# Copying the fields once into every tenth column of the factors' buffer, and transposing the next unit's rows last in a half unit from unit 9 on

## The chip, the cores and the metric

The kernel runs on one core of a Trainium2 chip. The metric is the device time of one execution in microseconds (us). A core has a matrix engine (TensorE; PE in the profile, and PEld for its weight loads), a vector engine (VectorE, DVE), an activation engine (ScalarE, ACT), GpSimd (POOL), and a queue for transfers (SyncE, SP). Each engine works through its own list of instructions in order and waits on semaphores that others raise. SBUF is the working memory (128 partitions), PSUM the memory that matrix products are written to; a PSUM bank holds 512 f32 columns.

## The reference

A recommendation tower for 512 samples. Each sample gathers 32 rows ("fields") of 64 numbers from 32 tables. Two layers of pairwise products follow, and a small network:

```python
e = jnp.stack([tbl_0[ids[:, 0]], ..., tbl_31[ids[:, 31]]], axis=1)        # 512 x 32 x 64
def _cin_layer(X, prev_x, W, b):
    x_i = jnp.einsum('bmd,bhd->bmhd', X, prev_x).reshape(bsz, m * h, d)
    return jnp.einsum('oc,bcd->bod', W, x_i) + b[None, :, None]
prev_x = X
for W, b in ((W0, b0), (W1, b1)):          # W0: 128 x (32*32), W1: 128 x (32*128)
    x_i = _cin_layer(X, prev_x, W, b)
    cin_outs.append(x_i.sum(axis=2))
    prev_x = x_i
h = jnp.concatenate([z, dense_ctx], axis=1)                               # 512 x 272
h = jnp.maximum(h @ W_top1 + b_top1, 0.0)                                 # 512
h = jnp.maximum(h @ W_top2 + b_top2, 0.0)                                 # 256
y = h @ W_top3
```

Only the sums over the 64 numbers of a field are wanted. So for each sample the kernel forms a table T: for each of the 32 fields, its inner product (over the 64 numbers) with 76 products of two fields or single fields and a column of ones. The weights of both layers, multiplied out once at the start, are then applied to T.

## The kernel before

The 512 samples are cut into 16 **units** of 32 samples (`UNIT`, `ALL`), and a unit into two **half units** g = 0, 1 of 16 samples. A half unit goes through these steps:

- POOL gathers its rows with four indirect DMAs (L626), 128 in all, in order, into one of four slots of `rows`.
- `transpose_rows` (L183) on PE turns them (two matrix instructions, four records in the trace) into a PSUM bank, XT[g].
- `act_xx` (L266) on ACT copies that bank, 128 x 256 f32, into `xx`; `act_gram` (L273) copies the same columns from `xx` into every sample's part of `prod`, in runs of 8.
- `products` (L281) on DVE makes five TENSOR_TENSOR instructions, a *set*: fields in PSUM times fields in `xx`, into `prod`. They cover 512 (OUTER), 256 (INNER), 256 (SQUARE), 128 (NEXT) and 1024 (the far pairs, the last line) columns: 2176 together. NEXT reads every second field (step `[2, 4]`) on both sides.
- `t_group`, twice (`t_half`, L236), on PE: inner products of the 32 fields (the stationary operand, from `xx`) with 154 columns of `prod` (the moving operand), on eight parts of the array, 64 records of matmul and of weight load for a half unit. It waits for `gram_ready` and `prod_ready`.
- `copy_t` (L240) on ACT (three of every four pairs of copies) and DVE copies T from PSUM to `t_sb`.
- `pack` (L425) on SP moves half of the far columns by DMA, and `contract` (L437) on PE applies the weights to T for a block of two units (b), in four parts. `copy_acc`, `sum_z`, `copy_z` finish the block; `l1`, `l2`, `l3` are the network.

Nothing schedules this at run time: the order on each engine is written out by hand at the end of `build`, as one function for each engine. For units 2 to 11 it is a loop (L666 on PE, L770 on ACT, L885 on DVE), and after it the rest is listed call by call. In the loop, PE does for half unit (u, g): transpose the rows of (u+1, g), `t_half(u, g)`, one part of `contract`. Only in unit 11 (`EVEN - 1`) the transposition comes after `t_half`. ACT does the two field copies of (u+1, g), then the copies of T of (u, g). DVE does its copy of T of (u, g), then the set of (u+1, g). A half unit is named (u, g) below. `copy_pairs` (L343), in the start-up, is an ACT copy of 424 columns whose single f32 words land 128 words apart.

## Time and profile before

| what | value |
| --- | --- |
| median of 3 runs | 196.04 us (195.92 to 197.17) |
| span of the profiled execution, first to last instruction | 194.2 us (the profile gives no other time of its own for it) |
| mean granted TensorE clock | 0.991 of full speed |
| busy: PE, PEld, ACT, DVE, POOL | 181.0, 157.7, 144.9, 137.3, 123.8 us |
| ACT copies of fields, L271 and L279, 32 of each | 12.3 and 14.0 us |
| sets on DVE, L288, 160 instructions | 85.7 us by the page's busy time, which counts overlap once |

Busy time says how full an engine is, not whether it decides the end: the profile's other views (stretches of time, waits, the chain of work that ended last, the timeline) say that. The profiled span is 1.84 us shorter than the median run; what lies around the span is the same for both kernels, as far as the profile can say.

### The profile page before, as it was taken

The page shows a single profiled execution, that of the slowest core. Times are in us where ns is not written, and L with a number is a line of the kernel's source. Part 1 is how long each engine was busy: PE and PEld are TensorE (multiplying, and loading weights), DVE is VectorE, ACT ScalarE, POOL GpSimd, SP SyncE. Part 2 cuts the span into 40 slices and gives each one's busy share as a digit, 9 for nine tenths or more (in the row PEclk, how much of TensorE's full clock was granted, in tenths as well). Part 3 has the DMA queues.
Part 4 walks back from the last instruction along what each step waited for, and adds up shares of the span by engine and source line. Part 5 has one row for each costly group of instructions (what it writes and reads, how often), then busy time and mean ns, then how long its engine had stood idle before and what let it go on. Part 6 is the DMA issues. An engine that isn't in the chain of part 4 may idle for free.

```text
span 194.2 us, 8803 instructions
## 1 busy us (share of the span) xinstructions
PE 181.0 (93%) x3815; PEld 157.7 (81%) x3815; DVE 137.3 (71%) x307; ACT 144.9 (75%) x349; POOL 123.8 (64%) x134
## 2 busy tenths in 40 slices
PE   6999999869669959999999999989999999999985
PEld 6999999749557738878898877868888879889984
DVE  2007799994499999999996499977765796693100
ACT  2499977549848997899868879979677797776333
POOL 3777787877777777777777777777777777000000
PEclk9999999999999997999999999999999999999999
DMA  6991111111123334427211411331141114010100
GB/s 182 311 339 33 27 29 24 29 25 30 27 51 64 84 83 75 118 54 177 50 30 30 81 30 30 50 58 30 32 83 32 30 32 75 17 23 14 29 3 0
DMA packets 16520, 12.26 MB, mean 63 GB/s; under 512 B 12513, under 2 KB 12897, under 8 KB 16482
## 3 DMA queue, kind: packets, MB, share of 16 engines
q1 hardware_dynamic: 12242, 7.44, 15.1%
q0 software_dynamic: 4096, 4.20, 11.2%
q8 instruction: 30, 0.49, 1.1%
q10 hardware_dynamic: 144, 0.07, 0.1%
q14 instruction: 8, 0.07, 0.1%
HBM read 9.59 MB, written 0.00 MB: 49 GB/s over the span
## 4 chain that ended last, share of the span: by engine, by line
POOL 47%; PE 31%; issue 16%; DMA 3%; ACT 2%; DVE 0%; ACTq 0%
POOL rows L626 47%; PE psum L458 13%; PE psum L220 7%; PE psum L545 3%; PE psum L527 3%; DMA rows<-table,idx 2%; PE psum L480 2%; PE psum L516 2%; PE psum L190 1%; DMA t_sb<-ids 1%; ACT t_sb L261 1%; PE psum L562 1%; DVE acc_sb L465 0%; ACT acc_sb L731 0%; ACT xx L271 0%
## 5 line engine op out<-in xcount | busy, mean ns | idle before, releaser
L626 POOL DMA_INDIRECT rows<-table,idx x128 | 123.1, 962 | 40.8 <-issue 38.7
L288 DVE TENSOR_TENSOR prod<-psum,xx 128x256 f32<-128x256 f32 (+3 forms) x160 | 85.7, 603 | 22.2 <-ACT xx L271 12.0
L261 ACT ACTIVATE t_sb<-psum 64x308 f32<-64x308 f32 (+1 forms) x180 | 76.4, 425 | 10.2 <-PE psum L205 3.9
L458 PE MATMUL psum<-coef,t_sb 128*64 128x128 f32 (+1 forms) x954 | 53.7, 275 | 0.0
L458 PEld LDWEIGHTS psum<-coef,t_sb 128*64 128x64 f32 (+1 forms) x954 | 47.4, 131 | 4.3 <-issue 4.1
L220 PE MATMUL psum<-prod,xx 64*32 64x154 f32 x1920 | 42.4, 300 | 2.0 <-ACT coef L731 0.9
L257 DVE COPY t_sb<-psum 64x308 f32<-64x308 f32 x64 | 30.8, 481 | 10.8 <-PE psum L220 9.5
L220 PEld LDWEIGHTS psum<-prod,xx 64*32 64x32 f32 x1920 | 30.7, 107 | 9.4 <-issue 5.9
L271 ACT ACTIVATE xx<-psum 128x256 f32<-128x256 f32 x32 | 12.3, 386 | 11.0 <-PE psum L190 10.6
L190 PE MATMUL psum<-ident,rows 128*128 128x128 f32 x64 | 13.6, 295 | 3.1 <-DVE prod L288 2.0
L358 DVE TENSOR_TENSOR t_sb<-t_sb,coef 128x64 f32<-128x64 f32 (+8 forms) x63 | 15.8, 321 | 0.2
L347 ACT ACTIVATE t_sb<-psum 128x424 f32<-128x424 f32 x16 | 12.0, 930 | 5.1 <-PE psum L318 5.1
L279 ACT ACTIVATE prod<-xx 128x256 f32<-128x256 f32 x32 | 14.0, 438 | 1.0
L353 ACT ACTIVATE coef<-psum 128x384 f32<-128x384 f32 (+1 forms) x24 | 12.1, 523 | 3.6 <-PE psum L339 1.8
L190 PEld LDWEIGHTS psum<-ident,rows 128*128 128x128 f32 x64 | 7.2, 145 | 7.3 <-issue 5.5
L318 PE MATMUL psum<-t_sb,w_sb 128*128 128x212 f32 x64 | 12.5, 356 | 0.0
L318 PEld LDWEIGHTS psum<-t_sb,w_sb 128*128 128x128 f32 x64 | 12.1, 202 | 0.1
L329 PE MATMUL psum<-t_sb,w_sb 128*128 128x192 f32 x64 | 11.1, 326 | 0.0
L458 PE MATMUL psum<-w0g_sb,t_sb 128*64 128x128 f32 (+1 forms) x144 | 9.2, 283 | 1.3 <-DVE t_sb L257 1.3
L329 PEld LDWEIGHTS psum<-t_sb,w_sb 128*128 128x128 f32 x64 | 10.3, 190 | 0.0
L458 PEld LDWEIGHTS psum<-w0g_sb,t_sb 128*64 128x64 f32 (+1 forms) x144 | 7.0, 134 | 3.6 <-issue 1.9
L527 PE MATMUL psum<-w_sb 128*128 128x128 f32 x64 | 9.3, 275 | 0.0
(39 smaller groups left out, 120.9 us busy)
## 6 DMA issues: line engine op xcount, KB each, us to landing
rows<-table,idx POOLq DMA_INDIRECT x128, 2.7
t_sb<-t_sb SPq DMA_DIRECT2D x28, 64.0 KB
w_sb<-w1t SPq DMA_DIRECT2D x3, 512.0 KB, 6.9
t_sb<-w0x SPq DMA_DIRECT2D x1, 768.0 KB, 10.3
w0g_sb<-w0g SPq DMA_DIRECT2D x1, 512.0 KB, 9.2
w_sb<-top SPq DMA_DIRECT2D x2, 256.0 KB
w_sb<-top SPq DMA_DIRECT2D x1, 512.0 KB
w_sb<-w1t SPq DMA_DIRECT2D x1, 384.0 KB, 4.7
```

Source lines behind the costliest of these rows:

```text
L190: last = pe.matmul(bank(XT[g], 128 * t, 128), rows[:, c:c + 2 * D], ident[:, :], is_transpose=True, start=True, stop=True)
L220: last = pe.matmul(bank(TG + 2 * (v % 2) + r, 2 * n * COLS, 2 * COLS, 32 * (2 * i + k), M), xx[u % 2][D * r:D * (r + 1), x:x + M], p[D * r ...
L257: last = copy(dst, src)
L261: copy_t(act, lambda o, i: act.activation(o, i, ACT.Copy), 0, u, v)
L279: act.activation(dst, src, ACT.Copy).then_inc(gram_ready, 1)
L288: return dve.tensor_tensor(at(p, col, out), at(psum, XT[g] * BANK + a, first), at(x, x0 + b, second), ALU.mult)
L318: last = pe.matmul(bank(w_bank(n), (x - x0) * 4 * VCOLS, 4 * VCOLS), w1_sb[:, x * O:(x + 1) * O], at(t_sb, w0p_at + x // HALF * 4 * VCOLS, ...
L329: last = pe.matmul(bank(w_bank(n), (x - x0) * NEAR_X, NEAR_X), w1_sb[:, x * O:(x + 1) * O], at(t_sb, w0x_at + x // QUART * NEAR_X, [[1, NE ...
L358: return dve.tensor_tensor(at(t_sb, dst, dims), at(t_sb, dst, dims), at(cross, src, src_dims), ALU.add)
L458: return pe.matmul(bank(ACC, half * O, O, j, width), t_sb[:, c:c + width], w, start=i < places, stop=i >= n - places, tile_position=(0, j))
L527: last = pe.matmul(l1_out(c, j), w1_sb[:, w:w + 128], w1_sb[:, z:z + CHUNK], start=False, stop=(n == 1))
L626: pool.indirect_dma_start(rows[:, c:c + D], None, table[:, :], bass.IndirectOffsetOnAxis(ap=idx[:, g:g + 1], axis=0))\
```

## The change

The buffer `xx` and the second copy go. One ACT copy writes each field from PSUM straight into `prod`, one field to every tenth column (`STEP`); a quarter sample takes 80 columns (`PITCH`) in place of 77, and the products are laid around the fields: the far pairs on every second column, written in two halves with a step of 4 words, OUTER and INNER with a step of 2, SQUARE and NEXT in runs. DVE reads its second operand, and PE its stationary operand, at a step of ten words. The PSUM side of all this, the number of instructions on PE, DVE, POOL and SP, and the bytes of the DMAs stay as they are. `gram_ready` goes. From unit 9 (`LATE`) on to unit 11, PE transposes the next rows at the end of the half unit, and ACT copies its fields after the copies of T.

```diff
+STEP = 10
+PITCH = STEP * GRAM
+AT_FAR, AT_FIELD, AT_OUTER, AT_INNER, AT_SQUARE, AT_NEXT, AT_ONE = 0, 1, 3, 43, 63, 72, 76
...
-        prod = [sb(f"prod{n}", SUB // 2 * 4 * COLS) for n in range(4)]
-        xx = [sb(f"xx{n}", SUB * M) for n in range(2)]
+        prod = [sb(f"prod{n}", SUB // 2 * 4 * PITCH) for n in range(4)]
...
+        def fields_of(p, j, r):
+
+            return at(p, 4 * j * PITCH + AT_FIELD, [[STEP, M]], D * r, D)
+
...
         def wide_group(pe, u, v):
...
                             last = pe.matmul(bank(TG + 2 * (v % 2) + r, 2 * n * COLS, 2 * COLS, 32 * (2 * i + k), M),
-                                             xx[u % 2][D * r:D * (r + 1), x:x + M],
-                                             p[D * r:D * (r + 1), y + 2 * k * COLS:y + 2 * (k + 1) * COLS],
+                                             fields_of(p, j, r),
+                                             at(p, (4 * j + 2 * k) * PITCH, [[PITCH, 2], [1, COLS]], D * r, D),
                                              start=True, stop=True)
...
             if v % 2 == 0:
-                pe.wait_ge(gram_ready, 2 * u + v // 2 + 1)
+                pe.wait_ge(fields_ready, 2 * u + v // 2 + 1)
...
-        def act_xx(act, u, g):
+        def copy_fields(act, u, g):
...
-            x0 = g * SUB // 2 * M
-            act.activation(xx[u % 2][:, x0:x0 + SUB // 2 * M], bank(XT[g], 0, SUB // 2 * M), ACT.Copy).then_inc(xx_ready, 1)
-
-        def act_gram(act, u, g):
...
-            src = at(xx[u % 2], g * SUB // 2 * M, [[GRAM, 2 * SUB], [1, GRAM]])
-            dst = at(prod[2 * (u % 2) + g], PAIRS, [[COLS, 2 * SUB], [1, GRAM]])
-            act.activation(dst, src, ACT.Copy).then_inc(gram_ready, 1)
+            act.activation(at(prod[2 * (u % 2) + g], AT_FIELD, [[STEP, SUB // 2 * M]]), bank(XT[g], 0, SUB // 2 * M), ACT.Copy)\
+                .then_inc(fields_ready, 1)
...
             def pairs(col, out, first, a, second, b):
-                return dve.tensor_tensor(at(p, col, out), at(psum, XT[g] * BANK + a, first), at(x, x0 + b, second), ALU.mult)
+                return dve.tensor_tensor(at(p, col, out), at(psum, XT[g] * BANK + a, first),
+                                         at(p, AT_FIELD + b * STEP, [[STEP * d, n] for d, n in second]), ALU.mult)
...
-            pairs(NEAR, [[COLS, 2 * SUB], [1, 2 * FAR]], [[HALF, SUB], [1, QUART], [0, QUART]], 0,
+            pairs(AT_FAR, [[PITCH, 2 * SUB], [2, 2], [4, FAR]], [[HALF, SUB], [1, QUART], [0, QUART]], 0,
                   [[HALF, SUB], [0, QUART], [1, QUART]], QUART).then_inc(prod_ready, 1)
...
-        EVEN = 12
+        EVEN, LATE = 12, 9
...
-                    if u < EVEN - 1:
+                    if u < LATE:
                         transpose_rows(pe, u + 1, g)
                     t_half(pe, u, g)
-                    if u == EVEN - 1:
-                        transpose_rows(pe, u + 1, g)
                     if b > 0:
                         contract(pe, b, 2 * (u % 2) + g)
                     if g == 0 and top_step(u, 7) is not None:
                         l1(pe, top_step(u, 7))
+                    if u >= LATE:
+                        transpose_rows(pe, u + 1, g)
...
```

On PE, units 9 and 10 (L190 and L191 transpose, L220 is `t_half`, L458 and L453 `contract`), before:

```order
L190 MATMUL psum<-ident,rows 128x128 x2
L220 MATMUL psum<-prod,xx 32x154 x32
L458 MATMUL psum<-coef,t_sb 64x128 x12
L190 MATMUL psum<-ident,rows 128x128 x2
L220 MATMUL psum<-prod,xx 32x154 x32
L458 MATMUL psum<-coef,t_sb 64x128 x16
L190 MATMUL psum<-ident,rows 128x128 x2
L220 MATMUL psum<-prod,xx 32x154 x32
L458 MATMUL psum<-w0g_sb,t_sb 64x128 x8
L458 MATMUL psum<-coef,t_sb 64x128 x13
L190 MATMUL psum<-ident,rows 128x128 x2
```

and with the change:

```order
L220 MATMUL psum<-prod 32x154 x32
L453 MATMUL psum<-coef,t_sb 64x128 x12
L191 MATMUL psum<-ident,rows 128x128 x2
L220 MATMUL psum<-prod 32x154 x32
L453 MATMUL psum<-coef,t_sb 64x128 x16
L191 MATMUL psum<-ident,rows 128x128 x2
L220 MATMUL psum<-prod 32x154 x32
L453 MATMUL psum<-w0g_sb,t_sb 64x128 x8
L453 MATMUL psum<-coef,t_sb 64x128 x13
L191 MATMUL psum<-ident,rows 128x128 x2
L220 MATMUL psum<-prod 32x154 x32
L453 MATMUL psum<-coef,t_sb 64x128 x12
```

Each transposition has moved behind one `t_half` and one part of `contract`: that of (11, 1), the last row of the first fence, now comes after the last row of the second.

On ACT, the end of unit 8 and units 9 and 10 (L271 and L279 are the two field copies, L270 the one copy, L261 copies of T, L731 and L726 `copy_acc`), before:

```order
L489 ACTIVATE w_sb<-psum,cin_bias 128x64 x2
L271 ACTIVATE xx<-psum 128x256
L279 ACTIVATE prod<-xx 128x32x8
L261 ACTIVATE t_sb<-psum 64x77x4 x6
L271 ACTIVATE xx<-psum 128x256
L279 ACTIVATE prod<-xx 128x32x8
L261 ACTIVATE t_sb<-psum 64x77x4 x6
L731 ACTIVATE acc_sb<-psum 128x256
```

and with the change:

```order
L484 ACTIVATE w_sb<-psum,cin_bias 128x64 x2
L261 ACTIVATE t_sb<-psum 64x77x4 x6
L270 ACTIVATE prod<-psum 128x256
L261 ACTIVATE t_sb<-psum 64x77x4 x6
L270 ACTIVATE prod<-psum 128x256
L726 ACTIVATE acc_sb<-psum 128x256
```

Two field copies have become one, and it stands behind the six copies of T.

## Rows read from the trace of the kernel before

**Rows 1.** The page's first part: busy time of each engine.
```profile
PE 181.0 (93%) x3815; PEld 157.7 (81%) x3815; DVE 137.3 (71%) x307; ACT 144.9 (75%) x349; POOL 123.8 (64%) x134
```

**Rows 2.** Stretches: from:to, length, busy time of PE, PEld, DVE, ACT, POOL; clock.
```profile
60.00:70.00 10.00, 9.95 (x287) 7.81 (x279) 9.77 (x18) 9.58 (x25) 7.56 (x9) 1.00 0.23 58
128.00:178.00 50.00, 49.48 (x1232) 42.97 (x1235) 34.50 (x66) 38.47 (x100) 28.33 (x30) 1.00 0.21 38
```

**Rows 3.** Timeline of DVE: start, length, line, operation, tiles, columns, count.
```profile
55.73 5.27 DVE L288 TENSOR_TENSOR prod<-psum,xx 128x512 f32<-128x512 f32 x10
...
91.95 2.68 DVE L288 TENSOR_TENSOR prod<-psum,xx 128x512 f32<-128x512 f32 x5
...
94.67 0.97 DVE L257 COPY t_sb<-psum 64x308 f32<-64x308 f32 x2
...
95.67 2.68 DVE L288 TENSOR_TENSOR prod<-psum,xx 128x512 f32<-128x512 f32 x5
...
126.60 2.68 DVE L288 TENSOR_TENSOR prod<-psum,xx 128x512 f32<-128x512 f32 x5
```

**Rows 4.** Timeline of DVE where it stood idle: in brackets, how long and for whom.
```profile
103.94 0.98 DVE L257 COPY t_sb<-psum 64x308 f32<-64x308 f32 x2 [1.87 <-PE psum L220]
...
110.34 0.98 DVE L257 COPY t_sb<-psum 64x308 f32<-64x308 f32 x2 [2.72 <-PE psum L220]
```

**Rows 5.** Groups by line and shape: count | busy us, mean ns of one | idle before.
```profile
L288 DVE TENSOR_TENSOR prod<-psum,xx 128x1024 f32<-128x1024 f32 x32 | 38.8, 1213 | 0.0
...
L279 ACT ACTIVATE prod<-xx 128x256 f32<-128x256 f32 x32 | 14.0, 438 | 1.0
...
L271 ACT ACTIVATE xx<-psum 128x256 f32<-128x256 f32 x32 | 12.3, 386 | 11.0 <-PE psum L190 10.6
...
L347 ACT ACTIVATE t_sb<-psum 128x424 f32<-128x424 f32 x16 | 12.0, 930 | 5.1 <-PE psum L318 5.1
...
L288 DVE TENSOR_TENSOR prod<-psum,xx 128x128 f32<-128x128 f32 x32 | 9.0, 281 | 0.0
...
L731 ACT ACTIVATE coef<-psum 128x512 f32<-128x512 f32 x10 | 5.3, 600 | 0.3 <-PE psum L410 0.2
```

**Rows 6.** The same view: weight loads of 32 and of 128 columns.
```profile
L220 PEld LDWEIGHTS psum<-prod,xx 64*32 64x32 f32 x1920 | 30.7, 107 | 9.4 <-issue 5.9 <-ACT coef L731 1.2 <-ACT t_sb L261 1.0
...
L480 PEld LDWEIGHTS psum<-stack,acc_sb 128*128 128x128 f32 x36 | 4.7, 190 | 2.6 <-issue 1.1 <-DVE acc_sb L465 0.8 <-ACT acc_sb L731 0.7
```

**Rows 7.** Timeline of ACT in the start-up.
```profile
14.11 0.42 ACT L271 ACTIVATE xx<-psum 128x256 f32<-128x256 f32 x1
...
14.89 5.32 ACT L347 ACTIVATE t_sb<-psum 128x424 f32<-128x424 f32 x7
```

**Rows 8.** Timeline of DVE in the start-up.
```profile
20.53 2.68 DVE L288 TENSOR_TENSOR prod<-psum,xx 128x512 f32<-128x512 f32 x5 [2.32 <-ACT xx L271]
```

**Rows 9.** Chain of waits, 120 to 160 us: start, length, engine, tile, line.
```profile
124.44 3.61 DMA rows<-table,idx
```

**Rows 10.** Timeline of PE in units 10, 11 and 13.
```profile
125.48 1.69 PE L458 MATMUL psum<-coef,t_sb 128*64 128x128 f32 x26
128.09 0.44 PE L190 MATMUL psum<-ident,rows 128*128 128x128 f32 x2 [0.92 <-DMA rows<-table,idx]
...
131.81 1.29 PE L220 MATMUL psum<-prod,xx 64*32 64x154 f32 x64
...
157.02 0.66 PE L480 MATMUL psum<-stack,acc_sb 128*128 128x64 f32 x4 [0.43 <-ACT acc_sb L731]
```

**Rows 11.** Timeline of PE: last transposition, and the last half unit.
```profile
170.13 0.44 PE L190 MATMUL psum<-ident,rows 128*128 128x128 f32 x2
...
177.23 1.29 PE L220 MATMUL psum<-prod,xx 64*32 64x154 f32 x64
```

**Rows 12.** The gathers' line: duration min/median/max in ns, first and last start.
```profile
L626 POOL DMA_INDIRECT rows<-table,idx x128: 940/944/1607, 3.5 to 164.4; - x128
```

**Rows 13.** The page's part on DMAs: median us from issue to landing.
```profile
rows<-table,idx POOLq DMA_INDIRECT x128, 2.7
```

More of the change, by code:

```diff
@@ L131, in build @@
         xt_done = sem("xt_done")
-        xx_ready = sem("xx_ready")
-        gram_ready = sem("gram_ready")
+        fields_ready = sem("fields_ready")
         prod_ready = sem("prod_ready")
@@ L185, in transpose_rows @@
             pe.wait_ge(gathered[u % UNITS][g], 16 * TILES // 2 * (u // UNITS + 1))
-            for ready in (xx_ready, prod_ready):
+            for ready in (fields_ready, prod_ready):
                 wait(pe, ready, 2 * (u - 1) + g + 1)
@@ L192, in transpose_rows @@
             last.then_inc(xt_done, 1)
+        def fields_of(p, j, r):
+            return at(p, 4 * j * PITCH + AT_FIELD, [[STEP, M]], D * r, D)
         def narrow_group(pe, u, v):
[L196 to L197 removed]
+            p = prod[2 * (u % 2) + v // 2]
             for n in range(GROUP // 2):
                 j = GROUP // 2 * (v % 2) + n
[L200 removed]
                 for k in range(2):
                     for e in range(2):
[L203 removed]
+                        y = (4 * j + 2 * k + e) * PITCH
                         for r in range(2):
                             last = pe.matmul(bank(TG + 2 * (v % 2) + r, n * COLS, COLS, 32 * (2 * e + k), M),
[L206 to L207 removed]
+                                             fields_of(p, j, r), p[D * r:D * (r + 1), y:y + COLS], start=True, stop=True)
             return last
         def wide_group(pe, u, v):
[L212 to L213 removed]
+            p = prod[2 * (u % 2) + v // 2]
             for n in range(2):
@@ L293, in products @@
                   [[QUART, 2 * SUB], [4, 2], [0, 2], [1, 2]], 2)
-            pairs(SQUARE, [[COLS, 2 * SUB], [1, QUART]], [[QUART, 2 * SUB], [1, QUART]], 0,
-                  [[QUART, 2 * SUB], [1, QUART]], 0)
-            pairs(NEXT, [[COLS, 2 * SUB], [1, 4]], [[QUART, 2 * SUB], [2, 4]], 0, [[QUART, 2 * SUB], [2, 4]], 1)
-            pairs(NEAR, [[COLS, 2 * SUB], [1, 2 * FAR]], [[HALF, SUB], [1, QUART], [0, QUART]], 0,
+            pairs(AT_SQUARE, [[PITCH, 2 * SUB], [1, QUART]], [[1, 2 * SUB * QUART]], 0, [[1, 2 * SUB * QUART]], 0)
@@ L298, in products @@
+            pairs(AT_NEXT, [[PITCH, 2 * SUB], [1, 4]], [[QUART, 2 * SUB], [2, 4]], 0, [[QUART, 2 * SUB], [2, 4]], 1)
+            pairs(AT_FAR, [[PITCH, 2 * SUB], [2, 2], [4, FAR]], [[HALF, SUB], [1, QUART], [0, QUART]], 0,
                   [[HALF, SUB], [0, QUART], [1, QUART]], QUART).then_inc(prod_ready, 1)
@@ L422, in build @@
         PARTS = (0, 13, 25, NEAR + 1, VCOLS)
-        T_COL = [*range(NEAR), COLS - 1, *range(NEAR, NEAR + FAR)]
+        T_COL = [AT_OUTER + STEP * a + 2 * b for a in range(4) for b in range(4)]
+        T_COL += [AT_INNER + STEP * m + 2 * n for m in range(2) for n in range(4)]
+        T_COL += [AT_SQUARE + n for n in range(QUART)] + [AT_NEXT + n for n in range(4)] + [AT_ONE]
+        T_COL += [AT_FAR + 4 * n for n in range(FAR)]
         def pack(sp, b):
@@ L431, in pack @@
                 for k in range(2):
-                    dims = [[CHUNK, FAR], [1, units * UNIT]]
-                    c, p = t_at(u) + NEAR * CHUNK, 2 * M * e + HALF * (1 - k)
+                    dims = [[4 * CHUNK, FAR], [1, units * UNIT]]
+                    c, p = t_at(u) + AT_FAR * CHUNK, 2 * M * e + HALF * (1 - k)
                     sp.dma_start(at(t_sb, c, dims, p + M * (1 - k), HALF),
-                                 at(t_sb, c + FAR * CHUNK, dims, p + M * k, HALF)).then_inc(packed[b], 16)
+                                 at(t_sb, c + 2 * CHUNK, dims, p + M * k, HALF)).then_inc(packed[b], 16)
         def contract(pe, b, part):
@@ L762, in fields_in @@
             def fields_in(u, g):
[L763 to L766 removed]
+                copy_fields(act, u, g)
+            copy_fields(act, 2, 1)
             copies(1, 0)
[L768 removed]
             copies(1, 1)
@@ L773, in _ @@
                 for g in range(2):
-                    if u < EVEN - 1:
+                    if u < LATE:
                         fields_in(u + 1, g)
-                        copies(u, g)
-                    else:
-                        copies(u, g)
-                        fields_in(u + 1, g)
+                    copies(u, g)
                     if g == 0 and top_step(u, 7) is not None:
                         l1_relu(act, top_step(u, 7))
+                    if u >= LATE:
+                        fields_in(u + 1, g)
                     if g == 1 and top_step(u, 7) is not None:
@@ L833, in _ @@
             for n in range(8):
-                last = dve.memset(at(prod[n // 2], COLS * (1 + SUB * (n % 2)) - 1, [[COLS, SUB]]), 1.0)
+                last = dve.memset(at(prod[n // 2], PITCH * SUB * (n % 2) + AT_ONE, [[PITCH, SUB]]), 1.0)
             last.then_inc(fills_ready, 1)
```

37 lines of the change are left out of this document (9 added, 28 removed).

## The prediction

> **What bounds the kernel now.** I read the busy times first, then stretches, then the timeline of the fullest engine, and the chain of waits last. PE looks like the bound over the whole run [rows 1]; the stretches say when that is true. From 60 to 70 us three engines are full at once: PE 9.95, DVE 9.77 and ACT 9.58 of 10 us. From 128 to 178 PE is busy for 49.48 of 50 us, while DVE and ACT fall to 69% and 77% [rows 2].
>
> In the first stretch DVE sets the pace. Its timeline is back to back: a set of 2.68 us, two copies of T of 0.97 together, the next set 3.72 us after the one before [rows 3]. It stands idle for 4.6 us in two gaps between 102 and 111, where PE is held up by the network's layers [rows 4]. Everything in this stretch that makes a set longer is paid in full, beyond those 4.6 us of cover; what makes ACT shorter is worth little as long as DVE has no gap.
>
> In the second stretch PE has its next work ready nearly always, so the end moves by PE's own work and its rare waits. Two of these touch the change: 0.92 us before the transposition of (11, 1), and 0.43 us before a `sum_z` that waits for ACT's `copy_acc` [rows 10]. The chain of waits shows what the first waited for: the last gather of (11, 1) landed 3.61 us after 124.44 [rows 9].
>
> **The change, part by part.**
>
> *One ACT copy in place of two.* The two take 386 and 438 ns; the first reads 256 columns and writes them side by side [rows 5]. The price of writing single words apart has one row of this engine: `copy_pairs`, 424 columns in 930 ns. Copies of 256 and 512 columns (386 and 600 ns) give 0.836 ns a column and 172 fixed, so `copy_pairs` pays (930 - 172) / 424 = 1.79 ns, 0.95 more [rows 5]. A step of 128 words is far from ten, but it is ACT's only one, and I take it: 172 + 256 x 1.79 = 630 ns for the new copy. Bounds: 386 and 630. So ACT has 0.19 us less a half unit (0.44 at the other bound). In the start-up, from the first field copy to the next `copy_pairs` is 0.78 us [rows 7], which becomes 0.59 with 630 in place of 386 + 438; but the second copy, on which DVE waits 2.32 us [rows 8], ends 0.24 later: +0.05 in all, from which DVE runs on without a gap. With the other bound it would be -0.4. In the stretch from 60 us DVE hides the rest. Before the `sum_z` that waits 0.43 us, ACT's queue holds one pair of field copies: -0.19.
>
> *DVE's second operand at a step of ten words, and its results at steps of 2 and 4.* This decides the case, and no row shows it. The nearest row of DVE is NEXT: it reads every second word, 128 columns in 281 ns. The far pairs, read and written in runs, take 1213 for 1024, so a column costs (1213 - 281) / 896 = 1.04 ns and the fixed part is 148: NEXT lies on the line of work in runs, and a step of two costs nothing [rows 5]. The other end is ACT's 0.95 ns a column. On all 2176 columns that would be 2.07 us on a set of 2.68; on the far results alone, the only ones with a step of 4, 0.97. I take nothing: same engine, same operand, and 10 is nearer to 2 than to 128. Both ends go into the range; a gain is excluded, since the sets already run at one column each 1.04 ns.
>
> The Trainium skill speaks against this choice. "Vector Engine (DVE) Microarchitecture Reference", section "5.2 Measured stream behaviour on trn2", says that a port keeps its full rate only over runs of two or more neighbouring words, and lists 1.73 ns against 1.054 when one source hops at every element. NEXT, at 281 ns, does not bear that out for a step of two. "SBUF — State Buffer", section "Door 1: The DMA port swizzle", gives a milder rule, two accesses to each 16-byte line; NEXT agrees with that one, ACT's 930 ns too, and ten words would pay by it. As an estimate from the first page's 1.73, a set would grow by 1.47 us and the kernel would take about 222.
>
> *PE's stationary operand at a step of ten words, its moving operand in two runs of 77.* No row has such a load. Loads of 32 and 128 columns take 107 and 190 ns, 0.865 ns a column [rows 6]. If that grew in ACT's ratio (1.79 / 0.836 = 2.14), a load would take 32 ns more. 1920 loads of 107 ns make 205 us inside 30.7 us of busy time [rows 6], so nearly seven run at a time; on each of eight parts of the array eight follow one another in a half unit: 0.25 us. It counts where PE binds, in the eleven half units from 128 us on: +2.8. I take nothing, with 0 and +2.8 as ends. A longer chain, all 64 in turn, is excluded by the overlap.
>
> *The wait on `gram_ready`* goes without effect: the set, which takes 2.68 us, ends after a copy of 0.44 that starts with it.
>
> *Transpositions last, units 9 to 11.* The work on PE is the same. The part of `contract` ahead of the transposition of (11, 1) ends at 127.17 [rows 10], with the change at about 126.8, since the transposition ahead of it has gone back too. Then come the transposition of (11, 0), `t_half` of (10, 1) with 1.29 us and a part of `contract`, and only then that of (11, 1), whose gather landed at 128.05 [rows 9]: the idle 0.92 us goes, and `t_half` of (11, 0), now at 131.81 [rows 10], starts at 130.9. What can be late instead is the set of (11, 0), which began at 126.60 [rows 3]: its rows are now transposed from 126.8 to 127.2, the field copy of 0.63 ends near 127.9, and the set near 130.6. Slack 0.3 us. The queue behind the moved steps: on ACT the field copy now waits behind six copies of T, and `copy_acc` behind the field copy; on DVE a set waits for it, and then the next copy of T. -0.92 taken; 0 if the slack is not there. The gathers wait for transpositions four units back and don't notice.
>
> The sum against the profiled execution: +0.05 - 0.19 - 0.92 = -1.06 on a span of 194.2, so 193.1. The median run lies 1.84 above that span: 196.04 - 1.06 = **195.0**. With the ends of the small terms (-0.4 for the start-up, no gain from the transpositions, loads at +2.8) this case alone gives 194.1 to 197.8.
>
> **The rivals.**
>
> *DVE pays for the steps (slower).* Mechanism: each column read ten words from the one before, or written four words apart, takes longer, and DVE has no gap to hide it. The price is 0.97 us a set (far results alone) to 2.07 (all). Three sets of the start-up and 28 from 55.73 on follow one another [rows 3, 8]. At 0.97: 55.73 + 2.9, two sets at 3.61, 26 half units at 4.69 end at 187.8; the last half unit of PE starts then in place of 177.23 and has 17.0 us to the end [rows 11]; with 1.84, 206.7. At 2.07, in the same way, 61.9 + 9.4 + 150.5 + 17.0 + 1.84 = 240.7. The middle is 224. It decides from about 0.3 us a set: the 16 sets before 103.9 (13 of the 28, three of the start-up) then use up the 4.6 us of idle time [rows 4]. For it: ACT's row with single words apart, and the two pages. Against it: NEXT.
>
> *The weight loads pay.* PE's half units grow by 0.25 us from 128 us on: 197.8. Against it: loads overlap nearly seven-fold.
>
> *ACT was the hidden bound (faster).* ACT is as full as DVE from 60 to 70 us [rows 2], and PE's second `t_group` of a half unit waits for its copies of T. If 0.19 to 0.44 us of each half unit counted, eighteen of them would give 3.4 to 7.9. The gathers stop it: the last starts at 164.4 [rows 12] and lands 2.7 [rows 13] to 3.6 later [rows 9], 167.1 to 168.0, while its rows are transposed at 170.13 [rows 11]. At most 2.1 to 3.0 can be won: 193.0 to 193.9. Against it: DVE's back-to-back timeline.
>
> **How the numbers follow.** One per cent, 1.96 us, is about what this measurement tells from no change. The forecast, 195.0, has 0.38; weight loads 0.08, of which 0.01 lie over 1% slower; ACT 0.18, over 1% faster; DVE 0.36, all slower, and spread over 206 to 241. Faster 0.18, same 0.38 + 0.07 = 0.45, slower 0.36 + 0.01 = 0.37. The range takes the gathers' bound below, 193.0, and the middle of the DVE case above, 224: outside it are half of that case, 0.18, and next to nothing below.
>
> **What the changed profile would show.** The sets: five DVE instructions with means of 281 to 1213 ns, as now, if steps are free; the far one at 2.0 us or more if not, and DVE full past 128 us. The field copy at 386 or at 630 ns. Weight loads of 32 columns at 107 or near 140, and `t_half` at 1.3 or 1.5 us. No wait for a gather at the transposition of (11, 1), and `t_half` of (11, 0) before 131. I am wrong in the sum if PE waits for a set in units 9 to 12, and wrong in the cause if the time falls while DVE's sets are longer.

## The result, and the profile after

The changed kernel takes 228.59 us (median of 6 runs, 228.34 to 229.03) against 196.6 (6 runs, 195.76 to 197.61) of the kernel before: a ratio of 1.1624, 95% interval 1.1589 to 1.1659. Forecast were 195.0 us, with a range of 193.0 to 224.0. So it is 16% slower, and lies 4.6 us beyond the range's upper end. The rival "DVE pays for the steps" is what happened. Some executions of a version take one or two per cent longer than its others; the ratios and intervals here leave these out, the medians do not. The profiled execution has a span of 226.9 us, 32.7 more than before.

The page of the changed kernel: the engines' busy time, and the chain of waits by engine and by line.

```profile
PE 190.2 (84%) x3815; PEld 163.9 (72%) x3815; DVE 188.4 (83%) x307; ACT 142.7 (63%) x317; POOL 123.7 (54%) x134
...
DVE 49%; PE 33%; ACT 5%; DMA 5%; issue 5%; POOL 1%; SPq 1%; DVEq 0%; ACTq 0%
DVE prod L280 33%; PE psum L453 12%; DVE t_sb L257 9%; PE psum L220 9%; DVE t_sb L350 7%; PE psum L402 3%; DMA rows<-table,idx 3%; PE psum L522 3%; PE psum L540 3%; ACT t_sb L339 2%; PE psum L511 2%; POOL rows L621 1%; DMA t_sb<-t_sb 1%; PE psum L475 1%; PE psum L191 1%
```

DVE has 51.1 us more of busy time with the same 307 instructions [rows 1]; no other engine comes near that. Half of the chain now runs through DVE, a third of it through the sets alone (L280). The same two stretches as before (length, busy time of PE, PEld, DVE, ACT, POOL, then the clock) tell where it binds:

```profile
60.00:70.00 10.00, 7.40 (x200) 6.07 (x198) 9.92 (x14) 4.72 (x11) 7.56 (x9) 1.00 0.31 54
...
128.00:178.00 50.00, 42.37 (x984) 34.65 (x969) 47.61 (x65) 32.93 (x83) 28.32 (x30) 1.00 0.22 39
```

In the first, PE, DVE and ACT were full together [rows 2]; now DVE is at 9.92, and PE and ACT fall to 7.40 and 4.72 of 10 us and wait for it. In the second, PE was busy for 49.48 of 50 us; now it is DVE that is full, with 47.61, and PE has 7.6 us of idle time. DVE's timeline, from the first of its 28 sets in a row to the last:

```profile
59.32 8.41 DVE L280 TENSOR_TENSOR prod<-psum,prod 128x512 f32<-128x512 f32 x10
67.76 0.98 DVE L257 COPY t_sb<-psum 64x308 f32<-64x308 f32 x2
...
166.16 4.25 DVE L280 TENSOR_TENSOR prod<-psum,prod 128x512 f32<-128x512 f32 x5 [1.73 <-issue]
...
198.67 4.30 DVE L280 TENSOR_TENSOR prod<-psum,prod 128x512 f32<-128x512 f32 x5 [0.55 <-issue]
...
204.01 4.31 DVE L280 TENSOR_TENSOR prod<-psum,prod 128x512 f32<-128x512 f32 x5
```

A set takes 4.2 to 4.4 us in place of 2.68, the copies of T 0.97 as before [rows 3], so a half unit of DVE takes 5.3 us. The two gaps of 1.87 and 2.72 us [rows 4] are gone: the only idle times between the sets are the two in brackets. Which instructions grew stands in the groups by line and shape (count, busy us, mean ns of one, idle time before):

```profile
L280 DVE TENSOR_TENSOR prod<-psum,prod 128x1024 f32<-128x1024 f32 x32 | 65.6, 2051 | 0.0
...
L280 DVE TENSOR_TENSOR prod<-psum,prod 128x512 f32<-128x512 f32 x32 | 34.5, 1080 | 13.9 <-ACT prod L270 10.8 <-issue 2.3
L220 PEld LDWEIGHTS psum<-prod 64*32 64x32 f32 x1920 | 33.8, 140 | 21.7 <-issue 13.5 <-ACT prod L270 5.1 <-ACT coef L726 1.0
L280 DVE TENSOR_TENSOR prod<-psum,prod 128x256 f32<-128x256 f32 x64 | 31.8, 540 | 0.0
...
L270 ACT ACTIVATE prod<-psum 128x256 f32<-128x256 f32 x32 | 20.7, 646 | 26.7 <-PE psum L191 26.4
...
L280 DVE TENSOR_TENSOR prod<-psum,prod 128x128 f32<-128x128 f32 x32 | 13.0, 406 | 0.0
```

The same groups of the kernel before that rows 5 does not have:

```profile
L288 DVE TENSOR_TENSOR prod<-psum,xx 128x256 f32<-128x256 f32 x64 | 23.8, 414 | 0.0
L288 DVE TENSOR_TENSOR prod<-psum,xx 128x512 f32<-128x512 f32 x32 | 22.1, 691 | 22.2 <-ACT xx L271 12.0 <-PE psum L190 6.9 <-issue 2.7
```

The far product went from 1213 to 2051 ns, NEXT, whose second operand is now read twenty words apart, from 281 to 406 [rows 5], OUTER from 691 to 1080, INNER and SQUARE from a mean of 414 to 540; a weight load from 107 to 140 [rows 6]; the one field copy takes 646, close to the 630 forecast. PE now waits for the sets (its list of waits: time in total, times, longest), and its last half unit starts late:

```profile
PE psum L191 <- DVE prod L280: 13.8, 9, 3.5
```

```profile
208.92 1.08 PE L453 MATMUL psum<-coef,t_sb 128*32 128x128 f32 x32 [1.28 <-DMA t_sb<-t_sb]
209.93 1.35 PE L220 MATMUL psum<-prod 64*32 64x154 f32 x64
```

The last half unit's products start at 209.93 in place of 177.23 [rows 11], 32.7 us later: all that the span has grown by. From there to the end it is 17.0 us, as before. The 209.93 can be counted up from DVE: the row of sets starts at 59.32 with two in 8.41; 26 half units at 5.31 make 138.1; the two gaps in brackets 2.3; that is 208.1 (the last set ends at 208.32). 1.6 us later PE has waited for a DMA of `pack`, done the last part of `contract`, and starts. TensorE's mean granted clock is lower too, 0.97 against 0.991, but the count goes by DVE's own times and leaves nothing over for it.

### The profile page after: what moved, and what is told of

It reads as the page before. It is cut to its first block, busy times and chain, and to the rows that moved or that the text cites. A ratio compares the mean times of both kernels' runs of the same rounds, so it can differ in the third digit from the quotient of the medians.

```text
span 226.9 us, 8743 instructions
## 1 busy us (share of the span) xinstructions
PE 190.2 (84%) x3815; PEld 163.9 (72%) x3815; DVE 188.4 (83%) x307; ACT 142.7 (63%) x317; POOL 123.7 (54%) x134
## 4 chain that ended last, share of the span: by engine, by line
DVE 49%; PE 33%; ACT 5%; DMA 5%; issue 5%; POOL 1%; SPq 1%; DVEq 0%; ACTq 0%
DVE prod L280 33%; PE psum L453 12%; DVE t_sb L257 9%; PE psum L220 9%; DVE t_sb L350 7%; PE psum L402 3%; DMA rows<-table,idx 3%; PE psum L522 3%; PE psum L540 3%; ACT t_sb L339 2%; PE psum L511 2%; POOL rows L621 1%; DMA t_sb<-t_sb 1%; PE psum L475 1%; PE psum L191 1%
## 5 line engine op out<-in xcount | busy, mean ns | idle before, releaser
L280 DVE TENSOR_TENSOR prod<-psum,prod 128x256 f32<-128x256 f32 (+3 forms) x160 | 136.9, 923 | 13.9 <-ACT prod L270 10.8
L261 ACT ACTIVATE t_sb<-psum 64x308 f32<-64x308 f32 (+1 forms) x180 | 77.0, 428 | 24.9 <-PE psum L220 17.9
L220 PE MATMUL psum<-prod 64*32 64x154 f32 x1920 | 47.5, 314 | 11.6 <-ACT prod L270 4.1
L453 PE MATMUL psum<-coef,t_sb 128*64 128x128 f32 (+1 forms) x954 | 55.7, 280 | 1.3 <-DMA t_sb<-t_sb 1.3
L453 PEld LDWEIGHTS psum<-coef,t_sb 128*64 128x64 f32 (+1 forms) x954 | 49.1, 134 | 6.1 <-issue 4.5
L220 PEld LDWEIGHTS psum<-prod 64*32 64x32 f32 x1920 | 33.8, 140 | 21.7 <-issue 13.5
L270 ACT ACTIVATE prod<-psum 128x256 f32<-128x256 f32 x32 | 20.7, 646 | 26.7 <-PE psum L191 26.4
L191 PE MATMUL psum<-ident,rows 128*128 128x128 f32 x64 | 13.4, 292 | 14.6 <-DVE prod L280 13.8
L191 PEld LDWEIGHTS psum<-ident,rows 128*128 128x128 f32 x64 | 7.0, 141 | 19.1 <-issue 17.8
L345 ACT ACTIVATE coef<-psum 128x384 f32<-128x384 f32 (+1 forms) x24 | 12.6, 527 | 4.8 <-PE psum L321 2.6
L310 PEld LDWEIGHTS psum<-t_sb,w_sb 128*128 128x128 f32 x64 | 11.3, 190 | 0.6 <-DMA w_sb<-w1t 0.6
L321 PEld LDWEIGHTS psum<-t_sb,w_sb 128*128 128x128 f32 x64 | 10.3, 190 | 1.1 <-ACT t_sb L339 1.1
L453 PE MATMUL psum<-w0g_sb,t_sb 128*64 128x128 f32 (+1 forms) x144 | 9.3, 284 | 1.3 <-DVE t_sb L257 1.3
L453 PEld LDWEIGHTS psum<-w0g_sb,t_sb 128*64 128x64 f32 (+1 forms) x144 | 7.1, 135 | 3.5 <-issue 1.7
L530 ACT ACTIVATE hid<-psum,top_bias 128x128 f32<-128x128 f32 x16 | 4.9, 368 | 6.1 <-PE psum L522 5.8
```

The lines of the kernel that those rows point to most:

```text
L191: last = pe.matmul(bank(XT[g], 128 * t, 128), rows[:, c:c + 2 * D], ident[:, :], is_transpose=True, start=True, stop=True)
L220: last = pe.matmul(bank(TG + 2 * (v % 2) + r, 2 * n * COLS, 2 * COLS, 32 * (2 * i + k), M), fields_of(p, j, r), at(p, (4 * j + 2 * k) * PI ...
L261: copy_t(act, lambda o, i: act.activation(o, i, ACT.Copy), 0, u, v)
L270: act.activation(at(prod[2 * (u % 2) + g], AT_FIELD, [[STEP, SUB // 2 * M]]), bank(XT[g], 0, SUB // 2 * M), ACT.Copy)\
L280: return dve.tensor_tensor(at(p, col, out), at(psum, XT[g] * BANK + a, first), at(p, AT_FIELD + b * STEP, [[STEP * d, n] for d, n in secon ...
L310: last = pe.matmul(bank(w_bank(n), (x - x0) * 4 * VCOLS, 4 * VCOLS), w1_sb[:, x * O:(x + 1) * O], at(t_sb, w0p_at + x // HALF * 4 * VCOLS, ...
```

## The experiments

The theory after the first reading: DVE's loss comes from its second operand, read ten words apart, and from results written four apart. Open was which of the two, whether distance or something else sets the price, and what the order and the weight loads are worth. Ratios are to the kernel before, run on the same chip; between versions they compare runs that in part are from different chips.

### The order alone

The kernel before, with the transpositions last from unit 9 on; `xx` and the layout stay.

```diff
-                    if u < EVEN - 1:
+                    if u < LATE:
                         transpose_rows(pe, u + 1, g)
                     t_half(pe, u, g)
...
                         l1(pe, top_step(u, 7))
+                    if u >= LATE:
+                        transpose_rows(pe, u + 1, g)
```

> The kernel before with the order alone changed: from unit 9 on the next rows are transposed and their fields copied last in a half unit. My account of the order: the 0.92 us for which PE waited for the gather of (11, 1) go, 0.995 of the time before (about 195.7 of 196.6), and no wait for a gather stands before that transposition. The rival, that the slack is not there: a set comes late by as much as is won, time 0.998 to 1.003, and PE waits for DVE in units 9 to 12.

Measured: 195.92 us (12 runs), ratio 0.9945, interval 0.9898 to 0.9991. The timeline of PE: `t_half` of (8, 1) and of (10, 0), the transposition of (11, 1), and `t_half` of (11, 0).

```profile
111.66 1.29 PE L220 MATMUL psum<-prod,xx 64*32 64x154 f32 x64
...
121.89 0.76 PE L220 MATMUL psum<-prod,xx 64*32 64x154 f32 x32 [0.20 <-issue]
122.94 0.76 PE L220 MATMUL psum<-prod,xx 64*32 64x154 f32 x32 [0.29 <-DVE t_sb L257]
...
129.33 0.44 PE L190 MATMUL psum<-ident,rows 128*128 128x128 f32 x2
...
130.09 1.62 PE L220 MATMUL psum<-prod,xx 64*32 64x154 f32 x64
```

and `t_half` of (8, 1) in the kernel before:

```profile
112.94 1.39 PE L220 MATMUL psum<-prod,xx 64*32 64x154 f32 x64
```

The transposition of (11, 1), at 129.33, no longer waits for its gather, and `t_half` of (11, 0) starts at 130.09, 1.72 us sooner than before [rows 10]. Most of that is not the order: `t_half` of (8, 1), ahead of every moved step, already starts 1.28 us sooner. In this execution of the kernel before, the granted clock was 0.57 from 72 to 74 us, close to the lower of its two levels (1.2 of 2.4 GHz), after PE had waited 1.95 us for a set; with the order alone PE waited there just as long, and the clock from 70 to 80 us is 1.00. 0.44 us are left for the order; forecast were 0.92. The two lines of (10, 0) say where the rest went: PE now waits 0.20 and 0.29 us there, the second time for a copy of T on DVE. Over all runs 0.55% are 1.1 us, with an interval of 0.2 to 2.0, which holds both.

### The layout alone

The changed kernel, with the order of the kernel before.

```diff
-        EVEN, LATE = 12, 9
+        EVEN, LATE = 12, 11
...
                     t_half(pe, u, g)
+                    if u >= LATE:
+                        transpose_rows(pe, u + 1, g)
```

> The changed kernel with the order of the kernel before: fields in every tenth column, only unit 11 transposes after its half unit. Theory (DVE's sets of 4.28 us set the pace from 59 us to the end): the order is worth little, 227.5 to 229.5 us, sets of 4.2 to 4.3 us. Rival (part of the 32 us comes from transposing late, which leaves DVE idle): 225 us or less.

Measured: 227.18 us (5 runs), ratio 1.1562, interval 1.1484 to 1.164; the far product takes 2054 ns, OUTER 1080, NEXT 407. The whole loss comes with the layout. Where DVE binds, no gain from the order can be measured: with and without it the intervals overlap.

### The second operand packed

ScalarE makes a packed copy first, then the spread one from it, and VectorE reads the packed one. VectorE writes as in the changed kernel, and TensorE still takes its weights ten words apart.

```diff
-            act.activation(at(prod[2 * (u % 2) + g], AT_FIELD, [[STEP, SUB // 2 * M]]), bank(XT[g], 0, SUB // 2 * M), ACT.Copy)\
+            act.activation(xx[u % 2][:, g * SUB // 2 * M:(g + 1) * SUB // 2 * M], bank(XT[g], 0, SUB // 2 * M), ACT.Copy).then_inc(xx_ready, 1)
+            act.wait_ge(xx_ready, 2 * u + g + 1)
+            act.activation(at(prod[2 * (u % 2) + g], AT_FIELD, [[STEP, SUB // 2 * M]]), xx[u % 2][:, g * SUB // 2 * M:(g + 1) * SUB // 2 * M], ACT.Copy)\
...
-                                         at(p, AT_FIELD + b * STEP, [[STEP * d, n] for d, n in second]), ALU.mult)
+                                         at(xx[u % 2], g * SUB // 2 * M + b, second), ALU.mult)
```

> The changed kernel, but ACT makes a packed copy of the fields first, as before, and DVE reads its second operand from that; the results are still written two and four words apart, PE still loads fields ten columns apart. Theory (the price is in reading the second operand ten or more words apart, 0.74 to 0.98 ns a column): sets fall to 2.6 to 2.8 us, the far instruction to 1.2 to 1.3 us, and the time to 196 to 200 us. Rival (writing single words costs as much and only hid under the read): the far instruction stays at 1.9 us or more, OUTER at 1.0 or more, the set at 3.8 or more, time 215 us or more. In between: both have a part.

Measured: 208.9 us (4 runs), ratio 1.0654, interval 1.0566 to 1.0741. DVE's groups:

```profile
L284 DVE TENSOR_TENSOR prod<-psum,xx 128x1024 f32<-128x1024 f32 x32 | 65.4, 2043 | 0.0
L284 DVE TENSOR_TENSOR prod<-psum,xx 128x512 f32<-128x512 f32 x32 | 24.8, 775 | 15.9 <-ACT xx L272 11.3 <-issue 2.7 <-PE psum L193 1.0
L284 DVE TENSOR_TENSOR prod<-psum,xx 128x256 f32<-128x256 f32 x64 | 23.7, 420 | 0.0
L284 DVE TENSOR_TENSOR prod<-psum,xx 128x128 f32<-128x128 f32 x32 | 8.9, 277 | 0.0
```

Four of the five products fall back to what they took before, or nearly (OUTER 775 against 691). The far product does not move by more than 8 ns, though its read is packed now: what is left is its write, four words apart. The time lies between the two that were expected, and both sides have a part; they do not add, since the far product was no dearer with both.

### Steps by themselves

Added behind the kernel's own work: products of 512 columns, ACT copies of 240 and weight loads of 32, at one step each. What is read is the mean of four instructions (64 for loads) in one execution.

```diff
+            for _ in range(4): step(dve, dve_step); dve.tensor_tensor(at(prod[0], 0, [[1, 512]]), at(psum, XT[1] * BANK, [[0, 2], [1, 256]]), at(coef, 0, [[1, 512]]), ALU.mult).then_inc(dve_step, 1)
...
+            for _ in range(4): step(dve, dve_step); dve.tensor_tensor(at(prod[0], 0, [[4, 512]]), at(psum, XT[1] * BANK, [[0, 2], [1, 256]]), at(coef, 0, [[10, 512]]), ALU.mult).then_inc(dve_step, 1)
...
+            for _ in range(4): step(act, act_step); act.activation(at(prod[1], 0, [[2, 240]]), at(psum, ACC * BANK, [[0, 2], [1, 120]]), ACT.Copy).then_inc(act_step, 1)
```

> The kernel before, and behind its own work four instructions each of DVE (512 columns, a packed PSUM operand times an SBUF operand, product in SBUF) with the SBUF operand read 1, 2, 3, 4, 6, 8, 10, 16 and 20 words apart, with the product written 1, 2, 3, 4 and 10 apart, and both; of ACT (240 columns) written 1, 2, 3, 4 and 10 apart; and half units of PE with weights 1, 2, 4, 8 and 10 apart. The output is that of the kernel before. Theory (a word that shares its 16 bytes with the one before is free): DVE about 0.69 us at steps 1 and 2, 1.0 us or more (0.7 ns a column more) from step 4 on, step 3 in between; writes at step 2 free, at step 4 not; weight loads 107 ns at steps 1 and 2, 140 from 4 on. Rival (every step over one word costs): 1.0 us from step 2 on. Rival (it grows with the distance): a steady rise from 1 to 20.

The groups, in the order of the lines: reads at steps 1, 2, 3, 4, 10 and 20 (L920 to L923, L926, L928), writes at 2 and 4 (L929, L931), both together at 10 and 4 (L934), pairs of words read at step 10 (L937).

```profile
L920 DVE TENSOR_TENSOR prod<-psum,coef 128x512 f32<-128x512 f32 x4 | 2.8, 688 | 0.1
...
L921 DVE TENSOR_TENSOR prod<-psum,coef 128x512 f32<-128x512 f32 x4 | 2.8, 691 | 0.1
...
L922 DVE TENSOR_TENSOR prod<-psum,coef 128x512 f32<-128x512 f32 x4 | 3.6, 901 | 0.1
...
L923 DVE TENSOR_TENSOR prod<-psum,coef 128x512 f32<-128x512 f32 x4 | 4.5, 1124 | 0.1
...
L926 DVE TENSOR_TENSOR prod<-psum,coef 128x512 f32<-128x512 f32 x4 | 4.2, 1050 | 0.1
...
L928 DVE TENSOR_TENSOR prod<-psum,coef 128x512 f32<-128x512 f32 x4 | 4.8, 1212 | 0.1
...
L929 DVE TENSOR_TENSOR prod<-psum,coef 128x512 f32<-128x512 f32 x4 | 2.8, 691 | 0.1
...
L931 DVE TENSOR_TENSOR prod<-psum,coef 128x512 f32<-128x512 f32 x4 | 4.2, 1058 | 0.1
...
L934 DVE TENSOR_TENSOR prod<-psum,coef 128x512 f32<-128x512 f32 x4 | 4.3, 1068 | 0.1
...
L937 DVE TENSOR_TENSOR prod<-psum,coef 128x512 f32<-128x512 f32 x4 | 2.8, 691 | 0.1
```

The price does not grow with the distance: nothing at 2, all of it at 4, and ten is cheaper than four. Pairs of words cost nothing at step ten. Read and write together cost what the dearer one costs (1068, against 1050 and 1058 alone). All this fits 16-byte lines, four f32 words: two words of one line are free, one word of each line is not. Whether it is the line or the jump that counts is not told apart yet, since pairs halve both.

### The far pairs at every second column, and nothing else

The changed kernel with its far results written two words apart. The read stays at ten.

```diff
-            pairs(AT_FAR, [[PITCH, 2 * SUB], [2, 2], [4, FAR]], [[HALF, SUB], [1, QUART], [0, QUART]], 0,
+            pairs(AT_FAR, [[PITCH, 2 * SUB], [2, 2 * FAR]], [[HALF, SUB], [1, QUART], [0, QUART]], 0,
...
-        T_COL += [AT_FAR + 4 * n for n in range(FAR)]
+        T_COL += [AT_FAR + 2 * n for n in range(FAR)]
...
-                    dims = [[4 * CHUNK, FAR], [1, units * UNIT]]
+                    dims = [[2 * CHUNK, FAR], [1, units * UNIT]]
...
-                                 at(t_sb, c + 2 * CHUNK, dims, p + M * k, HALF)).then_inc(packed[b], 16)
+                                 at(t_sb, c + 2 * FAR * CHUNK, dims, p + M * k, HALF)).then_inc(packed[b], 16)
```

> The changed kernel with one thing altered: the far products go to every second column (16 of one half, then 16 of the other) instead of every fourth; VectorE still reads its second operand ten words apart. Theory 'the dearer side sets the price' (VectorE fetches or stores 16-byte lines, reading and writing beside each other, so a step of ten on the read side is as dear as a step of four on the write side, and both together are no dearer than one): the far product stays at 2.0 to 2.1 us, the set at 4.2 us, the time at 226 to 229 us. Rival 'the far product pays for its writing only' (suggested by the packed read, which left it at 2.04 us): far 1.2 to 1.3 us, set 3.4 us, half unit 4.5 us instead of 5.3, time 204 to 210 us. Rival 'the prices of both sides add': far about 1.6 us, set 3.8 us, time 213 to 218 us.

Measured: 227.83 us (4 runs), ratio 1.1583, interval 1.1503 to 1.1664.

```profile
L280 DVE TENSOR_TENSOR prod<-psum,prod 128x1024 f32<-128x1024 f32 x32 | 63.6, 1987 | 0.0
```

1987 ns in place of 2051. Taking away the dear write gives next to nothing while the dear read stays; with the packed read above it was the other way round. Each side alone is enough for nearly the whole price (1987 and 2043 ns), and the rivals "writing only" and "both add" fall.

### Packed read, and the far pairs at every second column

The edits of "The second operand packed" and of the kernel just above, together:

```diff
+                                         at(xx[u % 2], g * SUB // 2 * M + b, second), ALU.mult)
...
+            pairs(AT_FAR, [[PITCH, 2 * SUB], [2, 2 * FAR]], [[HALF, SUB], [1, QUART], [0, QUART]], 0,
```

> The kernel with the packed read (ScalarE makes a packed copy of the fields first, 0.39 us, and then the spread one from it, 0.68 us; VectorE reads the packed one), and the far products at every second column instead of every fourth. Nothing of VectorE now needs more than one 16-byte line for two words; TensorE still takes its weights ten words apart and the rows are still transposed last from unit 9 on. Theory 'dearer side': far 1.2 to 1.3 us, set 2.7 to 2.9 us, VectorE no longer the bound (half unit of VectorE 3.8 us), time 194 to 199 us, near the kernel before. Rival 'any step over one word costs': far stays over 1.6 us, time over 202 us. Rival 'the spread weights pay as well' (33 ns a load, 64 loads in a half unit, if half of it shows: 1.0 us in a half unit; if the bound of the prediction holds: 0.25 us): time 202 to 204 us with VectorE idle and the half unit's products on TensorE at 1.5 us or more.

Measured: 197.06 us (10 runs), ratio 1.0037, interval 0.9992 to 1.0081. DVE's groups, the weight loads, and DVE's timeline where the kernel before had its gap of 2.72 us [rows 4]:

```profile
L284 DVE TENSOR_TENSOR prod<-psum,xx 128x1024 f32<-128x1024 f32 x32 | 38.9, 1216 | 0.0
L222 PEld LDWEIGHTS psum<-prod 64*32 64x32 f32 x1920 | 33.2, 138 | 9.6 <-issue 6.8 <-ACT coef L730 1.3 <-ACT t_sb L263 0.8
```

```profile
105.16 2.71 DVE L284 TENSOR_TENSOR prod<-psum,xx 128x512 f32<-128x512 f32 x5
110.57 0.98 DVE L259 COPY t_sb<-psum 64x308 f32<-64x308 f32 x2 [2.70 <-PE psum L222]
```

With both sides within lines, but for OUTER's results (16 words on ten lines, 768 ns where the kernel before has 691), a set is back at 2.71 us, DVE has its gaps again, and 31.5 us of the loss are gone (228.59 to 197.06), although the fields still stand ten words apart and TensorE still loads them so.

### Lines by themselves

The same way of measuring. Pairs of adjacent words, eight words from pair to pair, start at word 0, 1, 2 or 3 of a line: the jumps are the same four times, only the lines differ.

```diff
+            for _ in range(4): step(dve, dve_step); dve.tensor_tensor(at(prod[0], 0, [[1, 512]]), at(psum, XT[1] * BANK, [[0, 2], [1, 256]]), at(coef, 3, [[8, 256], [1, 2]]), ALU.mult).then_inc(dve_step, 1)
...
+            for _ in range(4): step(dve, dve_step); dve.tensor_tensor(at(prod[0], 3, [[8, 120], [1, 2]]), at(psum, XT[1] * BANK, [[0, 2], [1, 120]]), at(coef, 0, [[1, 240]]), ALU.mult).then_inc(dve_step, 1)
...
+            for _ in range(4): step(dve, dve_step); dve.tensor_tensor(at(prod[0], 0, [[1, 512]]), at(psum, XT[1] * BANK, [[0, 2], [1, 256]]), at(coef, 0, [[20, 128], [0, 2], [10, 2]]), ALU.mult).then_inc(dve_step, 1)
```

> The kernel before, with products, and weight loads, of one shape each added behind its own work (so the time of the whole says nothing): what is read is the mean of one. VectorE, 512 columns of which pairs of adjacent words are read every eight words, the pairs starting at word 0, 1, 2 or 3 of a line of four words. Theory 'lines': starts 0, 1 and 2 take 0.69 us as the packed read does, start 3, whose pairs lie across two lines, about 1.05 to 1.12 us, though the distances are the same. Rival 'jumps' (a price for every jump, or for its length): all four alike. The same for pairs written, with 240 columns: 0.35 to 0.41 us for 0, 1 and 2, 0.5 to 0.6 us for 3. Two words ten apart read in turn twice over (the INNER pattern): if the last two lines are kept, 0.69 us; if only the last, 1.05 us; four and eight words in turn 1.05 us unless more lines are kept. The same word twice, then ten further: 0.69 us. Steps of 5, 9, 12 and 18 words: 1.05 to 1.2 us each by 'lines', growing by 'distance'. TensorE's loads of 32 words at steps 1, 2, 3, 4, 10: 105, 105, between, 138, 138 ns.

Reads that start at word 2 and word 3 (L915, L916), writes at word 2 and word 3 (L919, L920), two and four words ten apart in turn, each twice (L921, L922), loads at steps 2 and 4 (L742, L744):

```profile
L916 DVE TENSOR_TENSOR prod<-psum,coef 128x512 f32<-128x512 f32 x4 | 4.5, 1137 | 0.1
...
L915 DVE TENSOR_TENSOR prod<-psum,coef 128x512 f32<-128x512 f32 x4 | 2.8, 691 | 0.1
...
L920 DVE TENSOR_TENSOR prod<-psum,coef 128x240 f32<-128x240 f32 x4 | 2.3, 580 | 0.1
...
L919 DVE TENSOR_TENSOR prod<-psum,coef 128x240 f32<-128x240 f32 x4 | 1.6, 408 | 0.1
...
L921 DVE TENSOR_TENSOR prod<-psum,coef 128x512 f32<-128x512 f32 x4 | 3.4, 841 | 0.1
...
L922 DVE TENSOR_TENSOR prod<-psum,coef 128x512 f32<-128x512 f32 x4 | 4.2, 1056 | 0.1
...
L744 PEld LDWEIGHTS psum<-prod,coef 64*32 64x32 f32 x64 | 1.1, 135 | 0.0
...
L742 PEld LDWEIGHTS psum<-prod,coef 64*32 64x32 f32 x64 | 1.1, 106 | 0.0
```

A shift by one word, from a start at word 2 to one at word 3, takes a read from 691 to 1137 ns and a write from 408 to 580. Starts at 0, 1 and 2 are alike (689, 691 and 691). So the line decides, and not the jump: this is the run that shows it. Steps of 5, 9, 12 and 18 words take 1056, 1055, 1038 and 1105, with no growth by distance. A line that is left and come back to is mostly paid for again: four words ten apart, read in turn twice over, touch only half a line a word and still take 1056, eight in turn the same, while each word read twice running takes 691. Two words in turn take 841, between the two values expected; how long a line is kept stays open. The far product in the changed kernel reads eight words in turn.

### Weights from the packed copy

The kernel with the packed read and the far pairs at every second column, with TensorE's weights read from the packed copy as well.

```diff
-            return at(p, 4 * j * PITCH + AT_FIELD, [[STEP, M]], D * r, D)
+            return xx[prod.index(p) // 2][D * r:D * (r + 1), (prod.index(p) % 2 * SUB // 2 + j) * M:(prod.index(p) % 2 * SUB // 2 + j + 1) * M]
```

> The kernel with the packed read and the far products at every second column, with TensorE's weights read from the packed copy as well; the spread fields are then only moving columns. Against the kernel with spread weights (ratio 1.0037 to the kernel before) it prices the loads ten apart in the whole kernel; against the kernel before with the new order alone (ratio 0.9945) it prices ScalarE's dearer second copy (0.68 against 0.44 us a half unit) and the steps of two that are left. Theory 'spread loads hide behind the matmuls' (the half unit's products on TensorE 1.35 against 1.29 us): loads back at 105 ns, 0.06 us a half unit or 1.9 us in all at most, ratio 0.995 to 1.004. Rival 'half of the 33 ns a load shows' (1.0 us a half unit): ratio 0.98 or less, which the kernel with the new order alone already speaks against. If the copy costs instead, the ratio stays at 1.002 to 1.006 with loads at 105 ns.

Measured: 196.44 us (12 runs), ratio 0.9952, interval 0.9917 to 0.9987.

```profile
L222 PEld LDWEIGHTS psum<-prod,xx 64*32 64x32 f32 x1920 | 29.5, 105 | 10.7 <-issue 6.8 <-ACT t_sb L263 1.5 <-ACT coef L730 1.3
```

The loads are back at 105 ns. Against 1.0037 that is 0.85%, 1.7 us, for the loads ten apart; by the ends of the two intervals, 0.1 to 3.2 us, and the two versions ran on different chips. The timelines show less: a `t_half` of PE that runs without a wait takes 1.35 us with the spread weights and 1.29 with the packed ones, 0.06 a half unit, or 1.8 us if it counted in all 30. And with the ratio at that of the order alone (0.9945), ScalarE's dearer second copy (671 ns, against 438 [rows 5]) costs nothing that can be measured.

## Why the prediction was wrong

**The step that failed** is "I take nothing", for DVE's second operand at a step of ten and its results at a step of four. In its place a set took 4.27 us against 2.68, 1.6 more, in a row of sets that paces the kernel to its end. The choice stood on NEXT, which reads every second word for nothing [rows 5], and on "10 is nearer to 2 than to 128". NEXT's row was read rightly: a step of two is free (691 ns against 688). What failed was to go from 2 to 10 by distance. Between them lies the line of four words: at two, each line gives two words, at ten one. None of the rows that I read has a DVE operand with one word to a line, so the row that looked nearest said nothing about ten; ACT's row with single words 128 apart, which I set aside as far and as another engine's, pointed the right way. For ACT itself I took it, and that came out: 646 ns against 630.

**The size** was inside the ends I gave. The set grew by 1.6 us (4.27 against 2.68), between 0.97 and 2.07 and near the middle, 1.5. That the middle came so close is chance, since no price of DVE went into it. The upper end was too high since ACT's 0.95 ns a column is more than DVE's 0.70 ((1050 - 691) / 512 at step ten) and 0.82 ((2051 - 1213) / 1024 in the far product), the lower too low since reads pay as well as writes. The rival's own sum with 1.6 us: 55.73 + 4.8 + two sets at 4.27 + 26 half units at 5.31 = 207.1, with 17.0 and 1.84 behind it 225.9. Measured are 228.59. The rest is known from the timeline: the row of sets starts 1.2 sooner than that sum has it, the two gaps before 166.16 and 198.67 take 2.3, and PE begins its last half unit 1.6 after the last set. Before the first of the two, the field copy stands on ACT behind four copies of the network and ends at 166.07; the set starts 0.09 later.

**The range** ended at 224, the middle of this rival, though the part on DVE had said that both ends go in; so half of the rival, a chance of 0.18, lay outside. The result is in that half. The narrower span for the forecast case, 194.1 to 197.8, was added up wrongly (its ends give 194.5 and 198.7), which moved nothing else.

**What held.** The bound: DVE paces the stretch from 60 us on, and its cover of 4.6 us [rows 4] was used up. The order: the wait of 0.92 us goes, and the set of (11, 0) is in time (it ends at 129.80, `t_half` starts at 130.09), as the kernel with the order alone shows; two new waits of 0.20 and 0.29 us, which the sum did not have, leave 0.44. In the changed kernel PE waits for sets, and no gain can be measured. The weight loads: 33 ns more a load, where the bound said 32; I took nothing for them, and once DVE is out of the way a half unit on PE is 0.06 us longer, where the bound said 0.25; in the whole time between 0.1 and 3.2 us show, which rules out neither next to nothing nor the bound's 2.8. "Hidden bound ACT" falls: with packed weights the second copy is 0.23 us longer than in the kernel with the order alone, and the time is the same within the noise. The -0.19 before `sum_z` and the +0.05 of the start-up cannot be seen beside a loss of 32 us and were not tried apart.

**The two rules of the Trainium skill.** The one in "SBUF — State Buffer", section "Door 1: The DMA port swizzle", that two accesses to each 16-byte line give the full rate, is what the runs bear out, for reads and writes of DVE and for TensorE's loads: 691 at a step of two, 1006 to 1212 from four on, 1137 when a pair lies across two lines. "Vector Engine (DVE) Microarchitecture Reference", section "5.2 Measured stream behaviour on trn2", had the price nearly (its 1.73 ns a column; here 1.76 without the fixed 148 ns), and the estimate from it, 222, was far nearer than the forecast, if not nearer than the middle of the rival, 224. Its condition, adjacent words from an even word on, is too strict: every second word is free, and so are pairs from word 1 on (691).

Of the versions tried, the order alone (0.9945) and the one with packed weights (0.9952) stand below the kernel before, by half a per cent and with intervals that end just under 1; both do without the one thing the change was built around, reading the spread fields as second operand and as weights.

## What to carry to other kernels

Count lines, not distances: for each operand of a DVE instruction in SBUF, how often the stream goes to another 16-byte line, for each f32 word. At half a move a word or less a layout was free here; at one move a word it cost 0.6 to 1.0 ns a column (0.3 for two words in turn). The operand in PSUM was not tried. When no row of the profile has an operand of that kind, the nearest step by number is no evidence; and an engine that runs back to back pays any such price in full, so the range must hold its upper bound. Here both sides had to go back within lines: one alone gave 0.8 us (the write, not beyond the noise) or 20 (the read), both 31.5.
